# Column transform split into column tiles of 64 and 34, and ScalarE's wait for GpSimd's sums moved behind its two copies

**Trace summary.** The page is one execution under the profiler, slowest core; times in us unless marked ns, Lnnn a source line. Parts: engine busy times, 40 slices in busy tenths (PEclk is TensorE's granted clock), DMA queues, the critical chain, the costliest instruction groups (busy, mean ns, idle before and its releaser), DMA issues. The chain is left out here.

```text
span 1579.1 us, 47621 instructions
## 1 busy us (share of the span) xinstructions
PE 1368.7 (87%) x19203; PEld 1285.5 (81%) x19203; DVE 889.8 (56%) x1514; ACT 480.9 (30%) x1134; POOL 344.3 (22%) x384
## 2 busy tenths in 40 slices
PE   7999999999999999999999999308999899849990
PEld 6888898898898898889889889308999888739990
DVE  1677777777777777777777777200111285521115
ACT  1333333333333333333333333103334322203330
POOL 0111111111111111111111111027777400040004
PEclk9999999999999999999999999758999987559995
DMA  7666666788865799955789864687555300057972
GB/s 279 239 233 231 231 234 235 252 266 268 268 213 210 240 264 262 264 210 214 240 267 266 267 218 161 107 159 221 158 157 158 93 1 1 1 172 212 270 224 69
DMA packets 195173, 317.13 MB, mean 201 GB/s; under 512 B 136968, under 2 KB 153148, under 8 KB 170556
## 3 DMA queue, kind: packets, MB, share of 16 engines
q1 hardware_dynamic: 183740, 283.35, 57.2%
q0 software_dynamic: 11392, 33.24, 7.3%
HBM read 277.22 MB, written 39.32 MB: 200 GB/s over the span
## 5 line engine op out<-in xcount | busy, mean ns | idle before, releaser
L313 PE MATMUL rows<-ktab,fold_y 128*64 128x98 f32 x12288 | 566.8, 250 | 0.5
L313 PEld LDWEIGHTS rows<-ktab,fold_y 128*64 128x64 f32 x12288 | 530.1, 137 | 21.9 <-DVE fold_y L372 6.4
L495 POOL TENSOR_TENSOR power<-token_rows 98x196 f32<-98x196 f32 x192 | 164.4, 856 | 838.6 <-ACT token_rows L447 838.6
L383 DVE TENSOR_TENSOR fold_x<-rows,high 128x392 f32<-128x392 f32 x384 | 199.3, 561 | 238.2 <-issue 141.9
L349 PE MATMUL cols<-ktab,fold_x 128*98 128x98 f32 x3072 | 318.5, 257 | 0.0
L349 PEld LDWEIGHTS cols<-ktab,fold_x 128*98 128x98 f32 x3072 | 286.3, 169 | 30.0 <-issue 12.3
L368 DVE TENSOR_TENSOR fold_y<-image 128x1024 f32<-128x1024 f32 x192 | 233.3, 1215 | 22.2 <-DMA image<-in_x 22.2
L372 DVE TENSOR_TENSOR fold_y<-image 128x1024 f32<-128x1024 f32 x192 | 233.0, 1213 | 0.0
L447 ACT ACTIVATE token_rows<-token_rows 98x392 f32<-98x392 f32 x192 | 101.8, 530 | 379.4 <-DVE token_rows L394 379.4
L651 PE MATMUL bank<-weight,by_sign 128*128 128x192 f32 x864 | 161.9, 346 | 20.1 <-ACT by_sign L849 20.1
L651 PEld LDWEIGHTS bank<-weight,by_sign 128*128 128x128 f32 x864 | 156.9, 264 | 20.6 <-issue 18.3
(11 more groups left out here) (148 smaller groups left out, 787.1 us busy)
## 6 DMA issues: line engine op xcount, KB each, us to landing
image<-in_x SPq DMA_DIRECT2D x192, 1024.0 KB, 4.9
power<-mags SPq DMA_DIRECT2D x28, 514.5 KB
power<-mags SPq DMA_DIRECT2D x56, 257.2 KB
w_fc<-in_w_fc SPq DMA_DIRECT2D x24, 576.0 KB, 4.4
w_proj<-in_w_proj SPq DMA_DIRECT2D x24, 576.0 KB, 5.6
weight<-in_tok_w SPq DMA_DIRECT2D x12, 432.0 KB, 5.3
low<-left_cols SPq DMA_DIRECT2D x192, 4.6 KB
low<-left_rows SPq DMA_DIRECT2D x192, 4.6 KB
```

The source lines that it names most:

```text
L313: mm = nc.tensor.matmul(parity(rows_ps[i][h][m:m + MH, j * U:(j + 1) * U], g), fold_y[:, i, 2 * g + a, q * P + m:q * P + m + MH], ktab[:, ...
L383: ins = nc.vector.tensor_tensor(fold_x[:, i, 2 * k:2 * k + 2].rearrange("p a u -> p (a u)"), a, b, op)
L495: ins = nc.gpsimd.tensor_tensor(power2[:, i].rearrange("p (w v) -> p w v", w=2), squares[:, i, :, 0:V], squares[:, i, ::-1, V:U], ALU.add)
```

**Starting point.**

| | before |
|---|---|
| time, median of 3 | 1583.46 us |
| profiled execution | 1580.93 us, span 1579.1 us |
| PE busy | 1368.7 us, 87% |
| VectorE (DVE) busy | 889.8 us, 56% |
| ScalarE (ACT) busy | 480.9 us, 30% |
| GpSimd (POOL) busy | 344.3 us, 22% |
| row products, line 313 | 12288, mean 250 ns |
| column products, line 349 | 3072, mean 257 ns |

**Computes.**

```python
f = jnp.fft.fftshift(jnp.fft.fft2(images))
f = f * mask.astype(f.dtype)
f = f[:, :, cy - 96:cy + 96, cx - 96:cx + 96]
power = jnp.abs(f).astype(jnp.float32)
```

**Change tried.** TensorE: each of the 16 column products of an image becomes two, with the stationary columns 0 to 63 and 64 to 97, which write partitions 0 to 63 and 64 to 97 of the same bank. ScalarE: in each step the wait for GpSimd's sum of two images back, which stood first, now stands behind the copies of `high` and `second`, right ahead of the root that needs the sum.

```diff
@@ columns, on TensorE
                 for t in range(2):
                     for g in range(2):
                         for a in range(2):
-                            mm = nc.tensor.matmul(
-                                parity(cols_ps[slot][0:V, t * U:(t + 1) * U], g),
-                                fold_x[:, i, 2 * g + a, t * V:(t + 1) * V], ktab[:, 2 * g + a],
-                                start=False, stop=g == 1 and a == 1, skip_group_check=True)
+                            for m in range(0, V, MH):
+                                high = min(m + MH, V)
+                                mm = nc.tensor.matmul(
+                                    parity(cols_ps[slot][m:high, t * U:(t + 1) * U], g),
+                                    fold_x[:, i, 2 * g + a, t * V + m:t * V + high], ktab[:, 2 * g + a],
+                                    start=False, stop=g == 1 and a == 1, skip_group_check=True)
                 mm.then_inc(cols_done, 1)
@@ steps, on ScalarE
                 for j in range(XB):
+                    copy_high(base + j, j, peeled and j < 2)
+                    if not (peeled and j == 0):
+                        copy_second(base + j - 1, j - 1, peeled and j - 1 < 2)
                     if not (peeled and j < 2):
                         act.wait_ge(added, base + j - 1)
-                    copy_high(base + j, j, peeled and j < 2)
-                    if not (peeled and j < 2):
-
                         if entry is not None and j == 2 and entry >= 2:
                             act.wait_ge(stage_out[entry % 2], 16 * FLUSH * (entry // 2))
                         root(base + j - 2, j - 2, *at(j - 2))
                     if not (peeled and j == 0):
-                        copy_second(base + j - 1, j - 1, peeled and j - 1 < 2)
                         square(base + j - 1, j - 1, peeled and j - 1 < 2)
```

**Outcome.** Faster: a run takes 8.2% less time than it did.

The changed kernel took 1456.88 us (median of 4 runs, 1455.38 to 1459.21), the kernel before beside it 1584.72 us (4 runs): a ratio of 0.9176, with a 95% interval of 0.9126 to 0.9226. That is 128 us less, outside the stated range of 1490 to 1535 us and 1.7 times the gain forecast.

A forecast was written before the change was run, and what follows sets the result against it. TensorE, the fullest engine, was held up by a ring of the others; 50 us from its gaps plus 25 us from tiling, together 75 us, gave 1508 us. With a small loss: 1510 us, 8 in 10 within 1490 to 1535.

The forecast's parts named there:

- the ring: In the transform, ScalarE's copy waits for GpSimd's sum (1.12 us), VectorE's fold for that copy (1.23 us), TensorE for VectorE (1.31 us).
- the value of the opened ring, 50 us: Moving ScalarE's wait lets TensorE run without gaps: 48 groups of four images at 1.0 us give back about 50 us.
- tiling at 25 us: Column products on TensorE: 32 tiled ones cost 1.43 us instead of 1.56 us, 0.13 us per image, 25 us in all.
- the price of a product: On TensorE: 16 column products cost 1.56 us, 98 ns each; 64 products of 64 stationary columns 2.86 us, 45 ns each.
- a loss to the DMA: While magnitudes are stored, the DMA share rises from 0.89 to 0.97; if transfers can't pack so densely, 5 to 20 us lost.
- shorter dips of the clock: On TensorE: the short drops of the clock may vanish with its gaps, set against the DMA loss; no size given.
- a small loss: Over the transform: what was left after setting the DMA share against the clock dips; no separate size given.
- The fear that tiles of 64 and 34 columns would not overlap: Column products: each of 32 costs 98 ns as now, adding 1.56 us per image, 300 us, ending near 1830 us.

**Why the prediction was wrong in size, and right in direction.**

**The main cause.** Two limits lay almost on top of each other, and the change moved both. Before, a ring of VectorE, ScalarE and GpSimd paced the transform at about 5.0 us per image: column fold, half of a row fold, combination, square, GpSimd's sum, the copy of `high` stuck behind the wait for that sum, next fold. TensorE's own work lay just below it, 18.51 us per four images against a pace of 19.93. Moving the wait opens the ring, and alone it brought the kernel from 1584 to 1523 us. Tiling the column products lowers TensorE's own work to 17.25 us per four images, and brought 1523 to 1457 us; alone, with the ring closed, it left the kernel at 1581 us. That is 47 intervals of 1.42 us, 67 us, and of 1.26 us, 59 us, against 124 us by which the last leftover products start earlier. Of the second part nine tenths are not faster products but fewer changes between tiled and untiled ones.

**Right: what bounds the kernel.** The prediction named the ring and said that GpSimd would leave it and TensorE run without gaps. It is busy 130 of 130 us, and the column fold, which idled 238 us in all, 1.24 us per image, now idles 82 us, nearly all of it for the row products themselves.

**Too small: the value of the opened ring, 50 us, measured 61.** The sum took TensorE's visible idle time, 1.0 us per four images. But the idle time counts only from the modelled end of a product, and only 39 of 47 groups of four showed a wait, mostly of 1.31 us: in the other eight the granted clock had fallen (in the one read closely, a mean of 0.67 over 5 us, 1.59 us lost in two phases), which ate up the wait: lost time that looks busy. The distance between the leftover products, 19.93 us on average, less the 18.51 us that the same phases take when nothing waits, holds all of it: 1.42 us. With the wait alone moved, the clock stayed at 1.00 in the stretches read, and the last leftover products start 61.1 us earlier; 47 such distances would be 67 us, but in that run the transform began 2.7 us later and its first group of four took 2.9 us more than the rest.

**Too small, and the main error: tiling at 25 us, measured 59 to 66.** The step that failed is the price of a product, taken by dividing a phase by its number of products: 1.56 us by 16 is 98 ns, 2.86 us by 64 is 45 ns, and 32 tiled products at 45 ns save 0.13 us per image. Both phases held, besides their products, the two changes per image between the 64-column tiles of the row transform and the full width, and the sum had no term for them. Away from such a change an untiled product costs 87 ns and a tiled one 42 ns, so 16 of the one and 32 of the other differ by only 0.03 us per image, some 6 us in all. The two changes cost 0.32 us per image (2.86 + 1.56 us less 2.71 us of row and 1.39 us of column products). Putting both transforms on 64-column tiles removes that in three of four images; in the fourth the untiled leftover products still stand between, and half of it stays. That makes some 1.1 of the 1.26 us per four images, about 54 us. So even the 25 us forecast were mostly cost of the changes, spread over the products: 0.13 us per image where the products by themselves gain 0.03.

Two things show it. The phases with no edit in them changed: 64 row products went from 2.86 to 2.70 us with the tiles, and stayed at 2.86 us with only the wait moved. And with the same 24 column products per image, 8 untiled and 16 tiled, put so that six more changes of tile occur, the kernel took 1697 us, not 1519: 0.94 us per image, 0.16 us per change. The Trainium skill, TensorEngine Tiling (Array Packing), section Key Properties, says that changing the tiling mode, not just the tile, drains TensorE. This case's traces fit it and give it a size: at a change the next product starts 0.175 to 0.180 us behind the start of the last, while the changed kernel goes from row to column products in 0.06 us. That the engine drains is not itself visible in them.

**Wrong: a loss to the DMA.** The prediction scaled a DMA share of 0.89 up to 0.97, feared 5 to 20 us for it in stretches that store magnitudes, set shorter dips of the clock against that, and kept a small loss. There the share was 0.80 to 0.88 after, while the rate rose from 261 to 267 GB/s before to 271 to 286. The share is not the used part of a fixed limit: the trace of before already held 6 us at a share of 1.09 and 324 GB/s. Images took 5.7 us to land, not 4.9, and nobody waited for one between 300 and 840 us of the changed kernel, with images four deep. The dips of the clock did go with the gaps, but they had cost no pace before either, since each took the place of a wait.

**The other side.** The fear that tiles of 64 and 34 columns would not overlap, at 1830 us, did not come true: they start 42 ns apart on average, as the 64-column products do.

**What to carry to other kernels.**

When several engines pace one loop, work out the length of each ring and of the fullest engine's own phases separately, and cost a change by the longest that is left; here the tiling alone was worth nothing that could be measured, and with the other half in place it was worth some 60 us. Judge such a phase by distances of starts between repeated landmarks and not by idle time, since lowered clocks and modelled ends hide waits as busy time. Take the price of one product from the middle of a run, and price the edges of the phase apart. Before mixing tiled and untiled products on TensorE, count the changes per iteration: here each cost 0.16 us, nearly two untiled products, and giving neighbouring phases the same tiling brought 54 us where the products themselves brought 6.

**What the hardware showed that was not expected.**

- A change between products with 64 and with 98 stationary columns cost 0.16 us, against 0.042 us for a tiled and 0.087 us for an untiled product, in phases otherwise free of waits. A change between 64 and 34 stationary columns cost nothing that shows.
- The granted clock fell to a mean of 0.67 over the 5 us behind a wait of 1.31 us in the kernel before, in some groups of four images and not in others. With the wait moved it stayed at 1.00 in the stretches read. But with only the tiles changed a wait of mostly 1.31 us stands in each of 47 groups, 60.4 us in all, and the mean clock was 1.00 from 70 to 1000 us. So such waits alone do not bring it down; what does was not tried.
- The DMA share of a stretch can pass 1 (1.09 at 324 GB/s), and can fall while the rate rises (0.89 at 261 GB/s, 0.80 at 271).
